# The first tap of a convolution moved to ScalarE, and its result kept in two buffers in turn

### What is the reference?

```python
x = jnp.einsum('bld,ed->bel', hidden_states, in_proj_w)          # hidden_states: [4, 512, 256]
xc = conv_general_dilated(x, conv_w, padding=[(d_conv - 1, 0)], feature_group_count=d_inner)   # d_conv = 4
x = silu(xc + conv_b[None, :, None])                             # "u" in the kernel
x_dbl = jnp.einsum('bdl,ed->bel', x, x_proj_w)
dt_low, Bm, Cm = jnp.split(x_dbl, [dt_rank, dt_rank + d_state], axis=1)
dt = softplus(jnp.einsum('brl,dr->bdl', dt_low, dt_proj_w) + dt_proj_b[None, :, None])
# the scan then uses dt, dt * u, and D * u
```

### Which lines change?

The first tap (weight 3 and the bias) is an `Identity` activation on ScalarE that reads the projection's PSUM bank, right behind the copy of the same bank to `x_pad`. It has a semaphore of its own, `conv0`, for which TensorE waits before it writes the bank again. VectorE does taps 1 to 3 alone. `u` is written to two buffers in turn, `u` and `u_kept`, and the copy between them goes; ScalarE waits for the products of two batches ago before it writes one. The three middle turns are written out in place of the hardware loop.

The hunk that exchanges the semaphore `kept` for `conv0` in the list of names is left out.

```diff
--- before.py
+++ after.py
@@ -124,6 +124,7 @@
         u = sb("u", [P, KT, T])
         u_kept = sb("u_kept", [P, KT, T])
         wraw, wi_nat = u_kept[:, :, 0:HD * 2], u_kept[:, :, T - dm.C:]
+        us = [u, u_kept]
         xdbl = sb("xdbl", [R + 2 * N, T])
         vraw = sb("vraw", [P, KT, T])
         ea = sb("ea", [P, KT, T])
...
@@ -238,10 +239,8 @@
 
         def batches(eng, body):
 
-            body(None, 0)
-            with eng.Fori(0, B - 1) as b:
-                body(b, eng.snap(b + 1))
-            body(B - 1, None)
+            for b in range(B + 1):
+                body(b - 1 if b else None, b if b < B else None)
 
         @block.gpsimd
         def _(pool):
@@ -274,15 +273,15 @@
 
             def times_u(g_, e):
                 pool.wait_ge(dt_ok, g_ * 4 + e + 1 + 4)
-                pool.wait_ge(kept, g_ * 4 + e + 1 + 4)
-                pool.tensor_tensor(mam[:, DTU, e], mam[:, DT, e], u_kept[:, e], ALU.mult).then_inc(dtu_ok, 1)
+                pool.wait_ge(u_ok, g_ * 4 + e + 1 + 4)
+                pool.tensor_tensor(mam[:, DTU, e], mam[:, DT, e], us[g_ % 2][:, e], ALU.mult).then_inc(dtu_ok, 1)
 
             batches(pool, body)
 
         @block.scalar
         def _(act):
             act.sem_inc(ct_ok, 1)
-            act.sem_inc(xpad_ok, 2)
+            act.sem_inc(conv0, 2)
             act.sem_inc(u_ok, 4)
             act.sem_inc(v_sb, 1)
             act.sem_inc(y0_ok, 4)
@@ -307,8 +306,11 @@
                     act.activation(sc[:, 1], sc[:, 0], ACT.Sqrt).then_inc(std_ok, 1)
                     for e in range(KT):
                         act.wait_ge(x_ps, f * 4 + e + 1)
-                        act.wait_ge(conv, f * 16 + 13 + e)
+                        act.wait_ge(conv, f * 12 + 9 + e)
                         act.copy(x_pad[:, e, 3:3 + T], xps[e % 2][:]).then_inc(xpad_ok, 1)
+                        act.wait_ge(u_ok, f * 4 + e + 1)
+                        act.activation(acc[:, e], xps[e % 2][:], ACT.Identity, bias=cb[:, e:e + 1], scale=cw[:, e, 3:4])\
+                            .then_inc(conv0, 1)
                 if g_ is not None:
                     act.wait_ge(m_ps, g_ * 5 + 1 + 5)
                     act.wait_ge(bc_st, g_ * 32 + 32)
@@ -325,9 +327,11 @@
                     for e in range(KT):
                         if e == 0:
                             act.wait_ge(m_ps, f * 5 + 1)
-                        act.wait_ge(kept, f * 4 + e + 1)
-                        act.wait_ge(conv, f * 16 + 12 + e + 1 + 16)
-                        act.activation(u[:, e], acc[:, e], ACT.Silu).then_inc(u_ok, 1)
+                        if f >= 2:
+                            act.wait_ge(dtu_ok, (f - 2) * 4 + e + 1 + 4)
+                            act.wait_ge(y0_ok, (f - 2) * 4 + e + 1 + 4)
+                        act.wait_ge(conv, f * 12 + 8 + e + 1 + 12)
+                        act.activation(us[f % 2][:, e], acc[:, e], ACT.Silu).then_inc(u_ok, 1)
                 if g_ is not None:
                     for e in range(KT):
                         act.wait_ge(av, g_ * 4 + e + 1)
@@ -348,8 +352,8 @@
                 if g_ is not None:
                     act.wait_ge(mam_st, g_ * 80 + 80)
                     for e in range(KT):
-                        act.wait_ge(kept, g_ * 4 + e + 1 + 4)
-                        act.activation(mam[:, Y0, e], u_kept[:, e], ACT.Copy, scale=dsk[:, e:e + 1]).then_inc(y0_ok, 1)
+                        act.wait_ge(u_ok, g_ * 4 + e + 1 + 4)
+                        act.activation(mam[:, Y0, e], us[g_ % 2][:, e], ACT.Copy, scale=dsk[:, e:e + 1]).then_inc(y0_ok, 1)
 
             batches(act, body)
 
@@ -357,10 +361,9 @@
         def _(dve):
             dve.sem_inc(xk_lo, 2)
             dve.sem_inc(k_lo, 1)
-            dve.sem_inc(conv, 16)
+            dve.sem_inc(conv, 12)
             dve.sem_inc(dv, 1)
             dve.sem_inc(r_ok, 4)
-            dve.sem_inc(kept, 4)
             dve.wait_ge(w_in, 160)
             dve.tensor_copy(wk_sp[:, HI], wraw[:, :, 0:HD]).then_inc(w_spl, 1)
             dve.tensor_copy(wv_sp[:, HI], wraw[:, :, HD:2 * HD]).then_inc(w_spl, 1)
@@ -374,15 +377,13 @@
 
             def convolve(f, j):
                 for e in range(KT):
-                    if j == 0:
-                        dve.wait_ge(xpad_ok, f * 4 + e + 1 + 2)
-                        dve.wait_ge(u_ok, f * 4 + e + 1)
-                        ins = dve.tensor_scalar(acc[:, e], x_pad[:, e, 3:3 + T], cw[:, e, 3:4], cb[:, e:e + 1],
-                                                ALU.mult, ALU.add)
+                    if j == 1:
+                        dve.wait_ge(xpad_ok, f * 4 + e + 1)
+                        dve.wait_ge(conv0, f * 4 + e + 1 + 2)
                     else:
-                        dve.wait_ge(conv, f * 16 + (j - 1) * 4 + e + 1 + 16)
-                        ins = dve.scalar_tensor_tensor(acc[:, e], x_pad[:, e, 3 - j:3 - j + T],
-                                                       cw[:, e, 3 - j:4 - j], acc[:, e], ALU.mult, ALU.add)
+                        dve.wait_ge(conv, f * 12 + (j - 2) * 4 + e + 1 + 12)
+                    ins = dve.scalar_tensor_tensor(acc[:, e], x_pad[:, e, 3 - j:3 - j + T],
+                                                   cw[:, e, 3 - j:4 - j], acc[:, e], ALU.mult, ALU.add)
                     ins.then_inc(conv, 1)
 
             def x_low(f, k):
@@ -407,22 +408,15 @@
                     dve.wait_ge(wq_st, f * 32 + 32)
                     dve.tensor_copy(wq_hi[:], wq_in[:]).then_inc(wq_h, 1)
                     if g_ is not None:
-                        for j in range(4):
+                        for j in range(1, 4):
                             convolve(f, j)
-                if g_ is not None:
-                    for e in range(KT):
-                        dve.wait_ge(u_ok, g_ * 4 + e + 1 + 4)
-                        dve.wait_ge(dtu_ok, g_ * 4 + e + 1)
-                        dve.wait_ge(y0_ok, g_ * 4 + e + 1)
-                        dve.tensor_copy(u_kept[:, e], u[:, e]).then_inc(kept, 1)
-
                 for kind, k in (("dt", 0), ("dt", 1), ("x", 0), ("dt", 2), ("x", 1), ("dt", 3), ("x", 2), ("x", 3)):
                     if kind == "dt" and g_ is not None:
                         dt_raw(g_, k)
                     if kind == "x" and f is not None:
                         x_low(f, k)
                 if f is not None and g_ is None:
-                    for j in range(4):
+                    for j in range(1, 4):
                         convolve(f, j)
                 if g_ is not None:
 
@@ -496,7 +490,7 @@
                     last.then_inc(c_ps, 1)
                 pe.wait_ge(ct_ok, f * 2 + 2 + 1)
                 for e in range(KT):
-                    pe.wait_ge(xpad_ok, f * 4 + e + 1)
+                    pe.wait_ge(conv0, f * 4 + e + 1)
                     for k in range(CT):
                         last = pe.matmul(xps[e % 2][:], wi_t[:, k, e * P:e * P + P], c_t[:, k], start=k == 0, stop=k == CT - 1)
                     last.then_inc(x_ps, 1)
@@ -507,7 +501,7 @@
                     pe.wait_ge(u_ok, g_ * 4 + 4 + 4)
                     pe.wait_ge(dv, g_ * 4 + 1)
                     for e in range(KT):
-                        last = pe.matmul(mps[0:R + 2 * N, :], xp_t[:, e], u[:, e], start=e == 0, stop=e == KT - 1)
+                        last = pe.matmul(mps[0:R + 2 * N, :], xp_t[:, e], us[g_ % 2][:, e], start=e == 0, stop=e == KT - 1)
                     last.then_inc(m_ps, 1)
                     pe.wait_ge(xd_ok, g_ + 1)
                 for kind, k in (("dt", 0), ("dt", 1), ("x", 0), ("dt", 2), ("x", 1), ("dt", 3), ("x", 2), ("x", 3)):
```

More of the change, by code:

```diff
@@ L139, in prepare @@
         names = ("w_in wq_ld wq_h wq_l wq_st ident0 ident1 w_tp w_sb w_spl zpad a_ok x_in c_in xn_ok var_ok "
-                 "std_ok tpx_ps xk_hi xk_lo k_ps k_hi k_lo v_ps v_sb c_ps ct_ok x_ps xpad_ok conv u_ok m_ps "
-                 "xd_ok dv av e_ok l_ok w_ok r_ok cor_ok dt_ok dtu_ok y0_ok chain xk_st v_st mam_st bc_st lmin wo_ld wo_h wo_l wo_st kt_st kept").split()
+                 "std_ok tpx_ps xk_hi xk_lo k_ps k_hi k_lo v_ps v_sb c_ps ct_ok x_ps xpad_ok conv0 conv u_ok m_ps "
+                 "xd_ok dv av e_ok l_ok w_ok r_ok cor_ok dt_ok dtu_ok y0_ok chain xk_st v_st mam_st bc_st lmin wo_ld wo_h wo_l wo_st kt_st").split()
         (w_in, wq_ld, wq_h, wq_l, wq_st, ident0, ident1, w_tp, w_sb, w_spl, zpad, a_ok, x_in, c_in, xn_ok, var_ok,
-         std_ok, tpx_ps, xk_hi, xk_lo, k_ps, k_hi, k_lo, v_ps, v_sb, c_ps, ct_ok, x_ps, xpad_ok, conv, u_ok, m_ps,
+         std_ok, tpx_ps, xk_hi, xk_lo, k_ps, k_hi, k_lo, v_ps, v_sb, c_ps, ct_ok, x_ps, xpad_ok, conv0, conv, u_ok, m_ps,
          xd_ok, dv, av, e_ok, l_ok, w_ok, r_ok, cor_ok, dt_ok, dtu_ok, y0_ok, chain, xk_st, v_st, mam_st,
-         bc_st, lmin, wo_ld, wo_h, wo_l, wo_st, kt_st, kept) = sems = [nc.alloc_semaphore("p_" + n) for n in names]
```

(1 more changed line is left out.)

### Where does the old version spend its time?

How to read it: one execution, slowest core, us unless ns; L and a number is a source line. 1 busy time by engine, 2 the same in 40 slices (tenths; PEclk the granted TensorE clock), 3 DMA queues, 4 the chain that set the end, 5 groups by cost and what they waited for, 6 DMA issues and landing times. The chain is left out here.

```text
span 2044.8 us, 32540 instructions
## 1 busy us (share of the span) xinstructions
PE 1733.3 (85%) x9034; PEld 1339.0 (65%) x9034; DVE 1495.6 (73%) x2670; ACT 1243.8 (61%) x2396; POOL 1234.3 (60%) x1049
## 2 busy tenths in 40 slices
PE   5664359998999999998999966898873999999965
PEld 3332136676667666766667645776662999999964
DVE  4789648887888878887888847576532777777743
ACT  3533448877787877777787735233111888888850
POOL 1345557775777667775777720166573777777762
PEclk9766679999999999999999988898896999999987
DMA  7665396656865676656755434264234999999995
GB/s 262 246 243 187 149 350 247 218 177 214 289 224 176 201 274 237 209 183 214 239 202 177 165 117 173 91 210 171 97 110 134 245 253 249 252 252 244 244 224 171
DMA packets 218437, 425.39 MB, mean 208 GB/s; under 512 B 20240, under 2 KB 145168, under 8 KB 205664
## 3 DMA queue, kind: packets, MB, share of 16 engines
q1 hardware_dynamic: 184576, 382.39, 54.9%
q0 software_dynamic: 33792, 42.23, 11.5%
HBM read 247.07 MB, written 177.48 MB: 208 GB/s over the span
## 5 line engine op out<-in xcount | busy, mean ns | idle before, releaser
L983 POOL TENSOR_TENSOR mam_s<-mam_s,hb 128x512 f32<-128x512 f32 x256 | 329.0, 1285 | 223.1 <-DVE hb L931 162.8
L1921 POOL DMA_INDIRECT s_ya<-y_s,xs_nat x192 | 306.6, 1597 | 129.5 <-issue 53.8
L975 POOL TENSOR_TENSOR hb<-mam_s,bcs 128x512 f32<-128x512 f32 x256 | 327.8, 1281 | 58.2 <-DMA mam_s<-s_mam 58.0
L926 DVE TENSOR_TENSOR_SCAN hps<-hps,hb 128x512 f32<-128x512 f32 x256 | 310.1, 1211 | 16.1 <-POOL hb L975 15.7
L778 PE MATMUL ops<-pt_s,v_s 128*128 128x512 f32 x512 | 270.5, 610 | 17.5 <-DVE o_s L910 15.1
L902 DVE TENSOR_REDUCE nmax<-sps 128x1 f32<-128x512 f32 x256 | 176.9, 691 | 108.8 <-PE sps L42 104.3
L841 ACT ACTIVATE p_s<-sps,nmax 128x512 f32<-128x512 f32 x256 | 175.7, 686 | 127.2 <-DVE nmax L902 125.5
L866 ACT ACTIVATE hps<-mam_s,a_neg 128x512 f32<-128x512 f32 x256 | 177.3, 692 | 71.9 <-DVE hb L931 43.4
L40 PE MATMUL ups<-wo_s,o_s 128*128 128x512 f32 x256 | 200.5, 783 | 3.5 <-DVE xa L921 3.4
L847 ACT ACTIVATE p_s<-p_s,rinv 128x512 f32<-128x512 f32 x256 | 187.5, 732 | 0.6 <-DVE rinv L906 0.6
L931 DVE TENSOR_TENSOR hb<-hps,bcs 128x512 f32<-128x512 f32 x256 | 171.9, 672 | 0.0
(11 more groups left out here) (301 smaller groups left out, 4756.2 us busy)
## 6 DMA issues: line engine op xcount, KB each, us to landing
s_xs<-blank SPq DMA_DIRECT2D x64, 1040.0 KB, 6.7
w_nat<-in_L_ffn_w SPq DMA_DIRECT2D x192, 256.0 KB, 4.2
wq_s<-s_wq SPq DMA_DIRECT2D x64, 512.0 KB, 4.4
bcs<-s_bc SPq DMA_DIRECT2D x64, 512.0 KB, 4.5
wo_s<-s_wo SPq DMA_DIRECT2D x32, 1024.0 KB, 7.3
xs_nat<-s_xs SPq DMA_DIRECT2D x96, 260.0 KB, 4.6
s_wo<-wo_sp SPq DMA_DIRECT2D x4, 2048.0 KB, 6.6
s_xk<-xk SPq DMA_DIRECT2D x4, 2048.0 KB, 7.6
```

The source lines that it names most:

```text
L926: dve.tensor_tensor_scan(hps[k % HP][:], hps[k % HP][:], hb[:, k % HB], 0.0, ALU.mult, ALU.add)\
L975: pool.tensor_tensor(hb[:, k % HB], mam_s[:, DTU, k % KT], bcs[:, n, 0], ALU.mult).then_inc(m_dbu, 1)
L983: pool.tensor_tensor(y, y, hb[:, k % HB], ALU.add).then_inc(m_add, 1)
L1921: pool.indirect_dma_start(scr.ya[t.r], bass.IndirectOffsetOnAxis(x_nat[:, t.q, c, TOK:TOK + 1].bitcast(U32), 0), y_s[:, t.f, c], None, com ...
```

### What were the times without the change?

| what | value |
|---|---|
| median of 3 runs | 2045.32 us (2041.38 to 2048.51) |
| the profiled execution's own time | 2046.53 us |
| its span | 2044.8 us |
| first issue of the next stage's loads | 263.39 us |
| VectorE busy, 86 to 145 us (one turn) | 50.48 of 59 us |
| ScalarE, GpSimd, TensorE busy, same stretch | 25.59, 26.17, 32.90 us |
| DMA share and rate, same stretch | 0.68, 246 GB/s |
| four first taps of the first batch (GpSimd idle) | 2.48 us |
| four first taps of the second batch | 0.54 and 5.07 us, 0.51 us idle between |
| ScalarE's copies to `x_pad`, third batch | 0.58 us each, 1.04 to 1.24 us idle between |
| ScalarE's table load at the loop's head (L305) | 1.28 us, three times |

### What did the forecast say?

The prediction took VectorE to bound the preparing stage. Savings of 23.2 + 4 + 3.7 + 6.4 = 37 us, or 19 us if GpSimd holds the taps, weighed about three to two, gave 31 us: 2,014 us, range 2,002 to 2,030.

### Did it help?

The kernel now needs 0.66% less time.

| what | before | after |
|---|---|---|
| median | 2041.62 us (5 runs, 2041.38 to 2048.51) | 2030.72 us (5 runs, 2029.67 to 2034.26) |
| ratio, 95% interval | | 0.9934 [0.9919, 0.9950] |
| span of the profiled execution | 2044.8 us | 2028.0 us |
| start to first rounding of Wq (VectorE) | 25.97 | 25.95 |
| first to second rounding | 34.33 | 31.06 |

The account below looks back on a forecast made before the run.

Parts of the forecast that it names:

- GpSimd idle: First taps: four such instructions were taken to need 2.48 us with GpSimd idle, against 10.29 us in the third batch.
- What bounds the stage: Preparing stage, about 263 of 2,045 us: VectorE bounds it, and what the stage loses the kernel should lose.
- The step that failed: Twelve remaining taps, third and fourth batch: GpSimd gives way to them, saving 11.6 us each; weighed about three to two.
- the other branch: Third and fourth batch: GpSimd holds VectorE for both subtractions, so each saves only about 2.5 us; weighed about two to three.
- The two branches: Whole kernel: 37 us saved if GpSimd gives way to the taps, 19 us if it holds them, about three to two.
- the cautious branch: Whole kernel: 19 us saved if GpSimd holds the taps, with the second batch still counted at about 4 us.
- The second batch: Second batch of the preparing stage: saves about 4 us, as its taps still wait for the projection.
- The first batch: First batch: saves 2.4 us, and about 1.3 us more because a table load at the loop's head goes.
- Behind the last batch: After the last batch: without four copies, the last step addition goes when GpSimd's sum frees its buffer, saving 6.4 us.
- had the room: ScalarE: four added passes of some 0.7 us fit into about 1.2 us idle between its copies, ahead of VectorE's turn.
- the way to slower: Wq's low half stored late by GpSimd, reload late: three batches lose some 15 us each, near 2,054 us; slower 0.02.

### Why the kernel gained 11 us and not 31

**Main cause.** The forecast was 2014 us, from 2002 to 2030; the kernel went from 2041.62 to 2030.72 us (ratio 0.9934 [0.9919, 0.9950]). That is faster, as forecast, but just outside the range and a third of the 31 us expected. (The forecast counted from 2045.32 us, the median of the three runs then known.) Most of the gain comes from the dropped copy of u. With the first tap put back on VectorE and the rest of the change kept, the ratio was 0.9930 [0.9907, 0.9952]; with nothing but the loop written out it was 0.9987 [0.9972, 1.0002]. By the traces, 3.1 of the stage's 14.75 us come from the written-out loop, 8.7 from the second buffer for u, and only 3.0 from the tap's move, which can't be measured in the kernel's time. The reason is GpSimd: its two subtractions of 2048 elements per batch, 4.5 us each by themselves, hold VectorE's taps while they run. In the third and fourth batch they used to hold the four first taps (10.29 us in place of 1.91), and now they hold the twelve others (16.53 us in place of 8.03). The wait, 8.4 us before and 8.5 us after, moved from one group of instructions to the next. When GpSimd was made to subtract behind the taps, these took 8.03 us and the kernel's ratio was 0.9815 [0.9787, 0.9843], with the stage 23.8 us shorter than after the change.

The four first taps by themselves take 1.91 us, not 2.48 as was read from the first batch with "GpSimd idle". GpSimd wasn't idle there: a subtraction ran until 37.88 us and held the first of the four until then.

```profile
33.35 4.53 POOL L263 TENSOR_TENSOR wo_sp<-wo_in,wo_sp 128x2048 fp32r<-128x2048 f32 x1 [1.54 <-ACT wo_sp L319]
...
37.05 1.11 DVE L380 TENSOR_SCALAR acc<-x_pad,cw,cb 128x512 f32<-128x512 f32 x1
```

The other three took 0.53 to 0.54 us each.

Where a page bears on this: the Trainium skill, "SBUF — State Buffer", section "Who interferes with whom", says that a VectorE instruction with two SBUF inputs contends with a GpSimd instruction that reads SBUF. In its section "SBUF: two separate sides" the Trainium skill says that the one that starts first holds the shared ports for all of its length. The trace of the third batch agrees: each subtraction costs the taps one wait of 4.2 to 4.3 us, not a share of every tap. The waits of GpSimd told below differ: a subtraction recorded as started lost to five or six taps that began behind it, and there the measurement decides.

**What bounds the stage**: that VectorE does, held. It was busy for 47.27 of 55.75 us from the third rounding to the fourth (50.31 of 58.83 before), its waits for GpSimd included, and the stage's 14.75 us arrived at the end of the kernel; the rest took 1779.4 in place of 1781.4 us.

**The step that failed** was to take one overlap for a rule. In the second batch of the kernel before, a subtraction of GpSimd began among the twelve taps and waited for their end and the four copies behind them, 9.99 us in all, with the taps unhindered. The prediction gave three chances in five that GpSimd would give way to them in every batch, worth 11.6 us each in the third and fourth. It gave way in none: the stretches fell by 3.1 us, close to the 2.5 us of the other branch. (The two branches, 37 and 19 us, weighed three to two give 30 us and not 31; that changes nothing here.) What had kept GpSimd out was what the change took away. With the first tap on VectorE and GpSimd started in the sixth of the later taps, it waited for the chain's end in all three turns (8.9 us, taps at 8.03 us, kernel at 0.9869 [0.9852, 0.9885]). Started at the same point with the tap on ScalarE, it got in at once (4.9 us, taps at 16.5 us, 0.9936 [0.9915, 0.9957]). One spare TENSOR_SCALAR ahead of the taps brought the waiting back (taps at 8.03 us, 0.9878 [0.9858, 0.9898]), save in the second batch, where gaps of 0.8 and 1.0 us lay between it and the last nine taps.

**The second batch**, forecast to save 4 us, lost 1.1 (55.76 in place of 54.65 us from its rounding of Wq to the next). It is the same step, in a place where even the cautious branch of 19 us did not apply it: the subtraction that used to wait now held the taps there too, for 4.2 us, which is more than the copy and the first taps' own work. With the first tap back on VectorE this stretch took 53.28 us. With 1.1 lost in place of 4 saved, the cautious branch would have come to 14 us, and the stage became 14.75 us shorter.

**The first batch**: 3.3 us saved against 3.7 forecast; with the tap left on VectorE it was 1.3 us, so the tap's move gave 1.9 of the 2.4 us counted for it. **Behind the last batch**, where the copies and their waits went: 6.42 us against 6.4; the last step addition starts 0.11 us after GpSimd's sum frees its buffer. **ScalarE** had the room in the third batch: the second of its copies to `x_pad` starts 1.71 us behind the first, where it was 1.82 us, though an activation of 0.79 us now lies between. In the second batch it had less: with GpSimd kept behind the taps, VectorE waited twice for an activation there, 0.96 and 0.97 us. No table load comes with it; the Trainium skill, "ScalarE: Activation LUTs", section "Table sets: the hidden batching unit", says that identity is in every set, and the trace agrees, since the `Identity` at 105.12 us follows the `Sqrt` at 104.08 us without a load.

**Reload of Wq**, the way to slower (GpSimd stores its half of Wq late, so the next batch waits for it): not seen. Even with GpSimd's subtractions put behind the taps, VectorE waited 0.28 us ahead of the rounding (0.30 before the change).

**What stays open** is how a TENSOR_SCALAR ahead of the chain keeps GpSimd out. It does so for later SCALAR_TENSOR_TENSOR taps alone: before the change, a subtraction that came during the first of the four first taps got in at that tap's end. And the rounding of Wq, a cast that also lies right ahead of the taps, does not do it.

### What carries over to other kernels?

Before counting an instruction's time as saved, split it into its own work and its wait for another engine's instruction; the wait can fall on whatever is next in the queue, here 8.4 of 10.3 us a batch. When two engines hold each other, move the one with slack behind the other's critical chain; here one semaphore wait was worth more than the whole change. An overlap seen once shows that it can happen, not that it will in another instruction mix.

### What did the runs show of the hardware?

- A GpSimd subtraction of 2048 elements took 4.51 us alone and 4.62 to 4.96 us when it got into a chain of VectorE taps with two SBUF inputs. It waited at most for the tap that ran and then held the next one to its own end (taps of 4.98 and 5.00 us among ones of 0.74 in the third batch after the change).
- The same subtraction took 8.31 to 9.99 us, up to 5.4 us of it waiting, over six taps and four copies, if a TENSOR_SCALAR lay ahead of the chain without a gap. This was so in the second batch of three kernels with the first tap on VectorE, in all turns of a fourth (8.85 and 8.86 us), and in two turns out of three with a spare instruction of 0.54 us (8.86 and 8.87 us).
- Four TENSOR_SCALAR of 512 elements took 1.91 us by themselves, 2.48 us when the end of one subtraction held the first of them, and 10.28 to 10.30 us beside two subtractions.
- Put behind the taps, the two subtractions took 4.51 us each and held nobody: the VectorE instructions beside them, which read PSUM, took 0.68 to 0.75 us, as they did with GpSimd idle.
